# Row sums of the last four groups on TensorE in f16 halves, first slot sums ahead of the last projection, and W loaded first, in a graph-attention kernel

## The chip, the cores and the metric

The kernel runs on one core of a Trainium2 chip. The metric is the device time of one execution in microseconds, as the median of several runs. Engines: TensorE (PE), VectorE (DVE), ScalarE (ACT), GpSimd (POOL) and SyncE (SP), which here only issues loads.

## The reference

One graph-attention layer with a residual, N = 4096 nodes, 128 features:

```python
h = jnp.maximum(_layernorm(x, axis=-1), 0.0)
Wh = h @ W
s1 = Wh @ a1
s2 = Wh @ a2
e = leaky_relu(s1[:, None] + s2[None, :], negative_slope=0.2)
att = jnp.where(adj > 0, e, -9e15)
att = softmax(att, axis=1)
out = x + elu(att @ Wh)
```

`x` is [4096, 128] f32, `adj` [4096, 4096] int32 (64 MB, about 0.2% ones and the diagonal), `W` [128, 128], `a1` and `a2` [128]. A row of `adj` without any neighbour would give the plain mean of all rows of Wh; the kernel keeps that mean (`meanS`) for such rows.

## The kernel before, in words

**Idea.** exp(leaky_relu(s1+s2)) is a product of a factor of s1 and a factor of s2, one pair of factors where s1+s2 is positive and another where it isn't. So for every column node the kernel keeps two scaled rows of [Wh, 1] (a = 0 and 1, `prod`), each split into a high and a low f16 half: `Y[:, slot, a, 0:258]`. A slot is 128 nodes, 4 slots are a group, and there are 8 groups (G) and 32 slots (S). The adjacency becomes fp8 masks: `V` (edge and positive sum) and `BT` (edge and the other sign). PE then sums masks times Y for each tile of 128 rows: `sum_a` (L1127) with V into bank PA, `sum_b` (L1131) with BT into bank PB. A tile (w, b) has 32 slots in two halves; a half is 16 slots, 32 matmuls. PA and PB are each two banks used in turn by b: PA0/TP and PB0/PR.

**Head.** SP loads x; ACT's queue loads the vectors a1, a2 and W. PE spreads the vectors over all partitions (L1067), sums the squares of W (L1070) and runs matmuls on ones without use of their result between (`keep_busy`). `wa_prod` on DVE (L543) gives W a1 and W a2. DVE normalises group 0, ACT group 1; `turn_h` transposes them on PE, `store_hT` (ACT) copies with the relu.

**Ramp.** For each group w from 2: `turn_x(w)` on PE (8 matmuls: x minus mean, transposed), `store_hT(w)` on ACT, `project(w)` on PE (Wh and s1, s2), `read_s12` and `scale_rows` on DVE (into `prod`), `factors` (exp of s2) and `high` (high f16 halves) on ACT, the low halves on POOL. ACT also makes the signs of s1+s2 for the masks. `sum_rows(g)` on PE adds the rows of Wh of group g, as f32 matmuls of `prod` with the inverse factors `invf`, into `p_mean`, for g = 0 to 5. The rows of the last two groups are summed by DVE: two scalings (L779), three additions (L796, L799), and one f32 matmul (L1210).

**Group 0 of the sums.** It has its own order of the eight halves: (0,0), (1,0), (0,1), (1,1), then (2,0) and so on; r counts them. r=2 and r=3 are cut into quarters, since their second half of Y is late. The half r=4 writes PA0 and PB0 again, so `wait_for_half` makes PE wait for `sums_read`, which counts `add_sums` on DVE; those wait for `scale_sums` on ACT.

**Loop.** Groups 1 to 6 run in a hardware loop on each engine, group 7 behind it. Ahead of the loop every engine reads `flag`, which says whether the split by factors is in range, and branches. `step(w, r)` on DVE is mask_b, the next `code_edges` (int32 adjacency to edge bytes, L452), mask_a, and the end work of a tile. `group(w)` on DVE runs the steps 1 to 7 of w and step 0 of w+1.

The order on every engine is written out by hand, with semaphores: nothing schedules. Of DVE's part around the changes:

```python
dve.wait_ge(mean_summed, G - 2)
dve.wait_ge(half_summed, 1 + FIRST_ORDER.index((0, 1)))
dve.wait_ge(partB_ready, 1)
dve.tensor_scalar(meanS[:, 0:D], p_mean, 1.0 / N, None, ALU.mult).then_inc(mean_ready, 1)
add_sums(0, 0)
```

Of the kernel before, what the change touches and what calls it, by code (L numbers as in the profile page):

```python
# [6 lines left out]
def build(nc, x, adj, adjT, W, a1, a2, out):  # L7
# [7 lines left out]
    P = 128  # L15
# [54 lines left out]
    with ctx:  # L70
        def sb(name, shape, dt):
            return ctx.enter_context(nc.sbuf_tensor(name, shape, dt))

        def sem(name):
            return ctx.enter_context(nc.semaphore(name))
# [95 lines left out]

        PX = PT[:, 0, :]

        projected = [m[:, :, :].rearrange("p h (s d) -> p (h s) d", s=B // H)[:, :, 0:D + 2] for m in (PT, PJ)]
# [43 lines left out]
        mean_summed = sem("mean_summed")  # L218
        rows_step = sem("rows_step")
        last_mean_summed = sem("last_mean_summed")  # L220
# [67 lines left out]
        def part(w, r):  # L288
            return (FIRST_ORDER if isinstance(w, int) and w == 0 else ORDER)[r]

        def last_rows(k):

            return prod[:, (G - 2 + k) % RING, :, 0, 0:D]

        def per_slot(a, n):

            return a.unsqueeze(2).to_broadcast([P, B, n])
# [129 lines left out]
        def _(dve):  # L427
# [336 lines left out]
            def group(w, last):  # L764

                for r in range(1, GH):
                    step(w, r, last)
                if not last:
                    step(w + 1, 0, False)

            dve.sem_inc(sums_read, 1)
            code_edges(0, 4)
            masks(0, 4)

            dve.wait_ge(y_ready, S)
            for k in range(2):
                dve.wait_ge(prod_ready, G - 1 + k)
                dve.wait_ge(inv_ready, G - 1 + k)
                dve.tensor_tensor(last_rows(k), last_rows(k), per_slot(invf[:, G - 2 + k, :], D), ALU.mult).then_inc(rows_step, 1)  # L779
            dve.wait_ge(e_ready, 1)  # L780

            dve.wait_ge(mean_summed, G - 2)
            dve.wait_ge(half_summed, 1 + FIRST_ORDER.index((0, 1)))
# [10 lines left out]
            add_sums(0, 1)  # L794
            dve.wait_ge(rows_step, 2)
            dve.tensor_tensor(last_rows(0), last_rows(0), last_rows(1), ALU.add).then_inc(rows_step, 1)  # L796
            for k, n in enumerate((2, 1)):
                dve.wait_ge(rows_step, 3 + k)
                dve.tensor_tensor(last_rows(0)[:, 0:n, :], last_rows(0)[:, 0:n, :], last_rows(0)[:, n:2 * n, :],  # L799
                                  ALU.add).then_inc(rows_step, 1)  # L800
            code_edges(0, 6)
            masks(0, 6)
            choose_path()
            code_edges(0, 7)
            masks(0, 7)
# [5 lines left out]
            dve.wait_ge(mean_ready, 1)  # L811
            dve.scalar_tensor_tensor(meanS[:, 0:D], PX[:, 0:D], 1.0 / N, meanS[:, 0:D], ALU.mult,
                                     ALU.add).then_inc(mean_ready, 1)
            dve.wait_ge(mean_ready, 2)

            dve.wait_ge(flag_ready, 1)
# [10 lines left out]
            with dve.Else():  # L827
                dve.wait_ge(v_ready, GH + 2)
                dve.wait_ge(at_ready, GH + 1)
                dve.wait_ge(sums_read, 4)  # L830
# [68 lines left out]
        @block.scalar  # L899
        def _(act):  # L900
            for a, v in enumerate((a1, a2)):
                act.dma_start(a_row[0:1, a * D:(a + 1) * D], v.unsqueeze(0)).then_inc(a_loaded, 16)
            act.dma_start(W_sb[:, :], W[:, :]).then_inc(w_loaded, 16)

# [18 lines left out]
            def factors(g):  # L923
                act.wait_ge(s12_ready, g + 1)
                act.wait_ge(shift_ready, 3)
                if g >= RING:
                    act.wait_ge(y_ready, (g - RING + 1) * B)
                    act.wait_ge(mean_summed, g - RING + 1)
# [25 lines left out]
            store_hT(0)  # L954
            normalise(1)
            store_hT(1)
            factors(0)
            factors(1)
# [55 lines left out]
            act.wait_ge(row_stored[1], 1)  # L1014
            signs(1, 0, 10)
            act.wait_ge(e_ready, 1)
            scale_sums(0, 0, True)
            signs(1, 10, 12)
            scale_sums(0, 1, True)
            signs(1, 12, 24)  # L1020
            scale_sums(0, RT, True)
# [36 lines left out]
        def _(pe):  # L1058
# [11 lines left out]
            nc.tensor.matmul(p_ssq, ones[:, :], wsq[:, :], start=True, stop=True).then_inc(ssq_done, 1)  # L1070
            keep_busy(PJ[:, 0, :], 2)
            pe.wait_ge(ident_ready, 1)
# [22 lines left out]
            def sum_rows(g):  # L1095
# [6 lines left out]
                t.then_inc(mean_summed, 1)  # L1102

            def project(w):
                pe.wait_ge(hT_ready, w + 1)
                pe.wait_ge(wext_ready, 1)
                if w >= 2:
                    pe.wait_ge(prod_ready, w - 1)
                    pe.wait_ge(s12_ready, w - 1)
                for b in range(B):  # L1110
                    t = nc.tensor.matmul(projected[w % 2][:, b, :], hT[:, w * B + b, :], Wext[:, :], start=True, stop=True)  # L1111
                t.then_inc(wh_done, 1)
# [20 lines left out]

            turn_h(0)
            keep_busy(PJ[:, 0, :], 2)
            pe.wait_ge(hT_ready, 1)
            pe.wait_ge(warep_ready, 1)
            nc.tensor.matmul(p_s2, warep[:, 1, :], columns(0, SHIFT_COLS), start=True, stop=True).then_inc(s2_spread, 1)
            project(0)
            turn_h(1)  # L1140

            pe.wait_ge(scale_step, 3)
            zero = ident[:, :].bitcast(mybir.dt.bfloat16)[0:1, 4:5]
            nc.tensor.matmul(PB0[:, :], zero.to_broadcast([1, P]), zero.to_broadcast([1, 512]), start=True, stop=False)
            project(1)
            pe.wait_ge(negident_step, 2)

            SUMMED = {3: (0,), 4: (1,), 5: (2,), 6: (3, 4), 7: (5,)}
            for w in range(ROWS, G):
                turn_x(w)  # L1150
                if w == ROWS:
                    spread_s1(0)
                for g in SUMMED.get(w, ()):
                    sum_rows(g)
                project(w)
                if w == ROWS + 2:
                    spread_s1(1)

            def wait_for_half(w, r):
# [13 lines left out]
                pe.sem_inc(half_started, 1)  # L1173

            def group(w, first, last):
                for r in range(GH):
                    b, hf = part(w, r)
                    for j in range(HS // 2 if first and r in (2, 3) else 0, HS):
                        s = hf * HS + j
                        if not (last and r == GH - 1):  # L1180
                            sum_a(r, b, s)

                        t = sum_b(r, b, s, first and b == 0)
# [31 lines left out]
            wait_for_half(0, 0)  # L1215
            group(0, True, False)
# [85 lines left out]
```

## Time and profile before

| | |
|---|---|
| median of 3 runs | 277.33 us (276.87 to 277.87) |
| profiled execution, own time | 278.07 us |
| its span, first to last instruction | 276.4 us |
| PE busy | 265.9 us (96%) |
| DVE busy | 246.1 us (89%) |
| ACT busy | 192.5 us (70%) |
| POOL busy | 43.5 us (16%) |
| slot sums (L1127, L1131), 2048 matmuls | 272 and 273 ns each, from issue to modelled end |

A matmul's length in a row includes its way through the array, so successive ones overlap; what one costs in a stream is the distance between two starts. For the same reason the idle time shown in brackets before a matmul is shorter than the time lost against a stream without a gap. An instruction's row can stand for several (xN), and an f32 matmul is recorded as two.

### The profile page before, as it was taken

The numbers are of one execution on the slowest core, as the hardware profiler recorded it, in microseconds if no ns is written. First come the engines' busy times: TensorE is split into PE (matmuls) and PEld (weight loads), VectorE is DVE, ScalarE is ACT, GpSimd is POOL, SyncE is SP. The second block draws the span as 40 slices with busy tenths as digits, with TensorE's granted clock in tenths as the row PEclk, the third lists the DMA queues.
The fourth block names the chain that finished last, engine by engine and source line by source line (L and its number), as shares of the span: only waits on it lengthen the run. The fifth ranks groups of instructions, "written<-read, shape, count | busy, mean of one in ns | idle before, by whom it ended". The sixth has DMA issues, their size and how long they took to land.

```text
span 276.4 us, 6634 instructions
## 1 busy us (share of the span) xinstructions
PE 265.9 (96%) x2303; PEld 231.5 (84%) x2303; DVE 246.1 (89%) x501; ACT 192.5 (70%) x335; POOL 43.5 (16%) x68
## 2 busy tenths in 40 slices
PE   7999999899899999999999999999999999999991
PEld 5888988788788888888888888888888888888880
DVE  4799999999799999987999789978997899789983
ACT  2589997997999877787778777877787778001020
POOL 4389992110000100010001000100010000100000
PEclk9999999999999999999999999999999999999997
DMA  7999808089988897888788868898888878100100
GB/s 216 418 437 429 339 0 306 0 302 420 413 311 321 331 376 285 322 337 289 285 311 337 299 273 303 308 337 303 289 318 330 301 249 330 81 2 0 40 19 26
DMA packets 7527, 73.19 MB, mean 265 GB/s; under 512 B 903, under 2 KB 1557, under 8 KB 3029
## 3 DMA queue, kind: packets, MB, share of 16 engines
q1 hardware_dynamic: 6624, 69.47, 66.7%
q0 software_dynamic: 736, 3.42, 3.2%
q8 instruction: 10, 0.16, 0.2%
q10 hardware_dynamic: 148, 0.07, 0.1%
q14 instruction: 9, 0.07, 0.1%
HBM read 70.85 MB, written 2.11 MB: 264 GB/s over the span
## 4 chain that ended last, share of the span: by engine, by line
PE 81%; DVE 10%; issue 4%; DMA 2%; ACT 1%; DVEq 1%; ACTq 0%
PE PR L1131 18%; PE TP L1127 18%; PE PB L1131 18%; PE PA L1127 17%; DVE V L452 3%; DVE BT L460 2%; DMA BT<-in_W 2%; PE PB L1100 2%; PE TP L1091 2%; PE TP L1090 2%; PE PJ L1111 1%; PE PT L1111 1%; DVE V L464 1%; PE PA L1122 1%; PE PJ L1062 1%
## 5 line engine op out<-in xcount | busy, mean ns | idle before, releaser
L920 ACT ACTIVATE T_mem<-s1row,s (+1 forms) x248 | 156.2, 710 | 2.7 <-issue 2.3
L1127 PE MATMUL PA<-Y,V 128*128 128x258 f16 x512 | 115.4, 272 | 1.8 <-issue 1.0
L1131 PE MATMUL PB<-Y,BT 128*128 128x258 f16 x512 | 115.5, 273 | 0.0
L1127 PE MATMUL TP<-Y,V 128*128 128x258 f16 x512 | 113.7, 272 | 0.0
L1131 PE MATMUL PR<-Y,BT 128*128 128x258 f16 x512 | 113.6, 273 | 0.0
L452 DVE TENSOR_SCALAR V<-adj_sb 128x2048 uint8<-128x2048 int32 x64 | 78.8, 1231 | 12.9 <-PE PR L1131 8.8
L1127 PEld LDWEIGHTS PA<-Y,V 128*128 128x128 fp8e4 x512 | 50.1, 98 | 9.6 <-issue 2.3
L1127 PEld LDWEIGHTS TP<-Y,V 128*128 128x128 fp8e4 x512 | 50.1, 98 | 7.4 <-issue 0.2
L1131 PEld LDWEIGHTS PB<-Y,BT 128*128 128x128 fp8e4 x512 | 49.5, 97 | 7.5
L1131 PEld LDWEIGHTS PR<-Y,BT 128*128 128x128 fp8e4 x512 | 49.5, 97 | 7.5
L460 DVE TENSOR_TENSOR BT<-V,T_mem 128x512 int32<-128x512 int32 x62 | 42.8, 691 | 1.7 <-ACT T_mem L920 1.5
L464 DVE TENSOR_TENSOR V<-V,BT 128x512 int32<-128x512 int32 x62 | 43.2, 696 | 0.3
L418 POOL DMA_DIRECT2D out<-scratch x7 | 7.6, 1091 | 193.2 <-DVE scratch L672 193.2
L987 ACT ACTIVATE WhM<-PR,E 128x258 f32<-128x258 f32 x16 | 7.6, 472 | 24.1 <-PE PR L1131 24.0
L987 ACT ACTIVATE WhM<-PB,E 128x258 f32<-128x258 f32 x16 | 7.6, 473 | 22.4 <-PE PB L1131 22.4
L400 POOL TENSOR_TENSOR Y<-WhM,Y 128x258 f16<-128x258 f32 x28 | 21.6, 803 | 0.0
L996 ACT ACTIVATE scratch<-scratch 128x128 f32<-128x128 f32 x4 | 1.2, 310 | 15.2 <-DVE scratch L694 12.2
L374 POOL TENSOR_TENSOR rstd<-rstd,minushalf 128x4 f32<-128x4 f32 x8 | 10.1, 1268 | 0.6
L431 DVE BATCH_NORM_STATS2 stats<-x_sb 128x6 f32<-128x128 f32 x32 | 6.9, 277 | 3.6 <-DMA x_sb<-in_x 3.6
L935 ACT ACTIVATE Y<-WhM 128x1032 f16<-128x1032 f32 x8 | 8.5, 1068 | 1.7 <-DVE WhM L487 1.6
L1091 PE MATMUL TP<-negident,mv 128*128 128x128 f32 x48 | 9.3, 275 | 0.0
L1090 PE MATMUL TP<-ident,x_sb 128*128 128x128 f32 x48 | 9.3, 275 | 0.0
(131 smaller groups left out, 187.5 us busy)
## 6 DMA issues: line engine op xcount, KB each, us to landing
adj_sb<-in_adjT SPq DMA_DIRECT2D x30, 2048.0 KB, 7.8
adj_sb<-in_adjT SPq DMA_DIRECT2D x4, 1024.0 KB, 10.2
x_sb<-in_x SPq DMA_DIRECT2D x8, 256.0 KB, 4.8
out<-scratch POOLq DMA_DIRECT2D x7, 256.0 KB, 3.1
s1row<-s_rows POOLq DMA_DIRECT2D x1, 1536.0 KB, 10.7
out<-scratch SPq DMA_DIRECT2D x4, 64.0 KB, 2.2
BT<-in_W ACTq DMA_DIRECT2D x1, 64.0 KB, 4.5
BT<-in_a ACTq DMA_DIRECT2D x2, 0.5 KB
```

The lines of the kernel that those rows point to most:

```text
L374: pool.tensor_tensor(rstd[:, slots(w)], rstd[:, slots(w)], minushalf[:, slots(w)], ALU.pow).then_inc(rstd_ready, 1)
L400: pool.tensor_tensor(Y[:, g * B + b, :, C:2 * C], prod[:, g % RING, b], Y[:, g * B + b, :, 0:C], ALU.subtract).then_inc(y_ready, 1)
L452: dve.tensor_scalar(V[:, r % R, :], adj_sb[:, b, hf * HC:(hf + 1) * HC], 0.0, float(EDGE), ALU.is_gt, ALU.mult).then_inc(v_ready, 1)
L460: dve.tensor_tensor(half_words(BT, r), half_words(V, r), signs, ALU.bitwise_and).then_inc(bt_ready, 1)
L464: dve.tensor_tensor(half_words(V, r), half_words(V, r), half_words(BT, r), ALU.bitwise_xor).then_inc(at_ready, 1)
L920: act.activation(T8[:, (w + 1) % 2, s, :], s1row[:, bass.ds(w * GC, GC)], ACT.Sign, bias=s12[:, s, 1:2]).then_inc(signs_ready, count)
L935: act.activation(y_half(g, 0), prod[:, g % RING], ACT.Copy).then_inc(high_ready, 1)
L987: act.activation(partB[:, b, :], PB[b % 2][:, 0:2 * C], ACT.Copy, scale=E[:, 1, bass.ds(w * B + b, 1)]).then_inc(partB_ready, 1)
L1090: nc.tensor.matmul(TP[:, b * P:(b + 1) * P], x_sb[:, s, :], ident[:, :], start=True, stop=False)
L1091: t = nc.tensor.matmul(TP[:, b * P:(b + 1) * P], mv[:, s, 0:1].to_broadcast([P, P]), negident[:, :], start=False, stop=True)
L1127: return nc.tensor.matmul(PA[b % 2][:, 0:2 * C], fp8_slot(V, r, s % HS), Y[:, s, 0, :], start=s == 0, stop=s == S - 1)
L1131: return nc.tensor.matmul(PB[b % 2][:, 0:2 * C], fp8_slot(BT, r, s % HS), Y[:, s, 1, :], start=s == 0 and not beside, stop=s == S - 1)
```

## The change

- The rows of groups 4 to 7 (LATE = 4) leave `sum_rows` and DVE's two scalings and three additions. DVE scales their inverse factors by 2^14, limits them to 65472 and splits them into two f16 numbers (`inv16`, 128 x 16 x 2): three small instructions waiting for one another. PE multiplies Y, both halves of a = 0, by them: 16 matmuls with two columns of weights into a free bank (`sum_late_rows`), behind the half r=4. DVE copies the 2 x 258 result to `rowsum`, and two f32 matmuls over two partitions give the sum on all partitions.
- PE does the first 7 slots (14 matmuls) of the first half ahead of `project(7)`.
- ACT's queue issues the load of W ahead of a1 and a2; PE has four `keep_busy` matmuls in place of two behind the sum of squares; `factors(0)` on ACT stands ahead of `store_hT(1)`.
- ACT does 8, 2 and 14 signs of group 1 between its scalings, where it did 10, 2 and 12.
- The masks of step (1, 1) on DVE, with the coding of (1, 2), stand ahead of the read of the flag, and every turn of the loop is moved on by one step.

The core of the diff:

```diff
-            def last_rows(k):
-                return prod[:, (G - 2 + k) % RING, :, 0, 0:D]
...
+            late = invf[:, G - LATE:G, :].rearrange("p g b -> p (g b)")
+            dve.wait_ge(inv_ready, G)
+            dve.tensor_scalar(late, late, 2.0 ** 14, MAX_F16, ALU.mult, ALU.min).then_inc(pieces_step, 1)
+            dve.wait_ge(pieces_step, 1)
+            dve.tensor_copy(inv16[:, :, 0], late).then_inc(pieces_step, 1)
+            dve.wait_ge(pieces_step, 2)
+            dve.tensor_tensor(inv16[:, :, 1], late, inv16[:, :, 0], ALU.subtract).then_inc(pieces_step, 1)
...
-                for r in range(1, GH):
+                for r in range(2, GH):
                     step(w, r, last)
                 if not last:
                     step(w + 1, 0, False)
+                    step(w + 1, 1, False)
...
-            dve.wait_ge(y_ready, S)
-            for k in range(2):
-                dve.wait_ge(prod_ready, G - 1 + k)
-                dve.wait_ge(inv_ready, G - 1 + k)
-                dve.tensor_tensor(last_rows(k), last_rows(k), per_slot(invf[:, G - 2 + k, :], D), ALU.mult).then_inc(rows_step, 1)
             dve.wait_ge(e_ready, 1)
-            dve.wait_ge(mean_summed, G - 2)
+            dve.wait_ge(mean_summed, G - LATE)
...
+            dve.wait_ge(late_summed, 1)
+            dve.tensor_copy(rowsum[:, :], p_late).then_inc(rowsum_ready, 1)
...
             dve.wait_ge(mean_ready, 2)
+            step(1, 1, False)
...
+            act.dma_start(W_sb[:, :], W[:, :]).then_inc(w_loaded, 16)
             for a, v in enumerate((a1, a2)):
                 act.dma_start(a_row[0:1, a * D:(a + 1) * D], v.unsqueeze(0)).then_inc(a_loaded, 16)
-            act.dma_start(W_sb[:, :], W[:, :]).then_inc(w_loaded, 16)
...
+            factors(0)
             store_hT(1)
-            factors(0)
...
-            signs(1, 0, 10)
+            signs(1, 0, 8)
             act.wait_ge(e_ready, 1)
             scale_sums(0, 0, True)
-            signs(1, 10, 12)
+            signs(1, 8, 10)
             scale_sums(0, 1, True)
-            signs(1, 12, 24)
+            signs(1, 10, 24)
...
-            keep_busy(PJ[:, 0, :], 2)
+            keep_busy(PJ[:, 0, :], 4)
             pe.wait_ge(ident_ready, 1)
...
+            def sum_late_rows():
+                pe.wait_ge(pieces_step, 3)
+                pe.wait_ge(y_ready, S)
+                for k in range(LATE * B):
+                    t = nc.tensor.matmul(p_late, inv16[:, k, :], Y[:, S - LATE * B + k, 0, :], start=k == 0,
+                                         stop=k == LATE * B - 1)
+                t.then_inc(late_summed, 1)
...
-            SUMMED = {3: (0,), 4: (1,), 5: (2,), 6: (3, 4), 7: (5,)}
+            SUMMED = {3: (0,), 4: (1,), 5: (2,), 6: (3,)}
...
+                if w == G - 1:
+                    wait_for_half(0, 0)
+                    for s in range(EARLY):
+                        sum_a(0, 0, s)
+                        sum_b(0, 0, s, True)
                 project(w)
...
-                    for j in range(HS // 2 if first and r in (2, 3) else 0, HS):
+                    begun = (EARLY, 0, HS // 2, HS // 2)[r] if first and r < R else 0
+                    for j in range(begun, HS):
...
+                        sum_late_rows()
                     if first and r == R + 2:
-                        pe.wait_ge(rows_step, 5)
+                        pe.wait_ge(rowsum_ready, 1)
                         pe.wait_ge(mmB_ready, 1)
-                        nc.tensor.matmul(PX[:, 0:D], ones[:, :], last_rows(0)[:, 0, :], start=True,
-                                         stop=True).then_inc(last_mean_summed, 1)
+                        for k in range(2):
+                            t = nc.tensor.matmul(PX[:, 0:D], ones[0:2, :], rowsum[:, k * C:k * C + D], start=k == 0,
+                                                 stop=k == 1)
+                        t.then_inc(last_mean_summed, 1)
```

Three places in the program's order. A row is: line, instruction, what it writes<-reads, size and count.

DVE from the end of the ramp to `add_sums(0, 0)`, the read of PA that releases PE's half r=4 (the first two rows are the masks of that half), before:

```order
L460 TENSOR_TENSOR BT<-V,T_mem 128x512
L464 TENSOR_TENSOR V<-V,BT 128x512
L779 TENSOR_TENSOR WhM<-WhM,invf 128x4x128 x2
L785 TENSOR_SCALAR meanS<-PB 128x128
L638 SCALAR_TENSOR_TENSOR WhM<-PA,E,WhM 128x258
```

and now, with the three small steps that stand earlier in the same engine's row:

```order
L499 TENSOR_REDUCE stats<-s 128x4
L614 TENSOR_SCALAR invf<-invf 128x16
L616 CAST inv<-invf 128x16
L618 TENSOR_TENSOR inv<-invf,inv 128x16
L621 TENSOR_REDUCE mm<-s 128x1
...
L467 TENSOR_TENSOR BT<-V,T_mem 128x512
L471 TENSOR_TENSOR V<-V,BT 128x512
L795 TENSOR_SCALAR meanS<-PB 128x128
L653 SCALAR_TENSOR_TENSOR WhM<-PA,E,WhM 128x258
```

The two scalings of 128 x 512 are gone and three steps of 128 x 16 have come in ahead.

PE behind the half r=4 of group 0, at the f32 matmul on the extremes of s2 (mmD), before:

```order
L1127 MATMUL PA<-Y,V 128x258
L1131 MATMUL PB<-Y,BT 128x258
L1206 MATMUL PT<-mmD,ones 128x2
L1127 MATMUL PA<-Y,V 128x258
L1131 MATMUL PB<-Y,BT 128x258
```

and now:

```order
L1145 MATMUL PA<-Y,V 128x258
L1149 MATMUL PB<-Y,BT 128x258
L1231 MATMUL PT<-mmD,ones 128x2
L1118 MATMUL PJ<-Y,inv 2x258 x16
L1145 MATMUL PA<-Y,V 128x258
L1149 MATMUL PB<-Y,BT 128x258
```

Sixteen matmuls stand between r=4 and r=5.

DVE at the entry of the loop (TENSOR_LOAD reads the flag), before:

```order
L452 TENSOR_SCALAR V<-adj_sb 128x2048
L812 SCALAR_TENSOR_TENSOR meanS<-PT,meanS 128x128
L817 TENSOR_LOAD flag
```

and now:

```order
L459 TENSOR_SCALAR V<-adj_sb 128x2048
L818 SCALAR_TENSOR_TENSOR meanS<-PT,meanS 128x128
L467 TENSOR_TENSOR BT<-V,T_mem 128x512
L459 TENSOR_SCALAR V<-adj_sb 128x2048
L471 TENSOR_TENSOR V<-V,BT 128x512
L824 TENSOR_LOAD flag
```

The three instructions of step (1, 1) have moved from behind the branch to ahead of the flag.

## Rows read from the trace of the kernel before

**Rows 1.** The stages: start:end, length, busy us of each engine (instructions), granted clock, DMA.
```profile
13.65:38.31 24.66, 24.11 (x198) 22.39 (x197) 24.11 (x77) 23.45 (x44) 23.18 (x33) 1.00 0.80 340
75.00:265.00 190.00, 190.00 (x1702) 165.37 (x1701) 173.29 (x300) 129.61 (x220) 7.64 (x7) 1.00 0.72 267
```

**Rows 2.** Timeline of PE: start, length, instruction, [idle before, its releaser].
```profile
52.72 0.27 PE L1131 MATMUL PR<-Y,BT 128*128 128x258 f16 x1
54.03 0.27 PE L1127 MATMUL PA<-Y,V 128*128 128x258 f16 x1 [1.03 <-issue]
...
72.50 0.27 PE L1131 MATMUL PB<-Y,BT 128*128 128x258 f16 x1
73.57 0.27 PE L1127 MATMUL PA<-Y,V 128*128 128x258 f16 x1 [0.80 <-DVE V L464]
```

**Rows 3.** Timeline of DVE ahead of the half r=4.
```profile
52.04 1.29 DVE L779 TENSOR_TENSOR WhM<-WhM,invf 128x512 f32<-128x512 f32 x2
53.25 0.28 DVE L785 TENSOR_SCALAR meanS<-PB 128x128 f32<-128x128 f32 x1
53.45 0.48 DVE L638 SCALAR_TENSOR_TENSOR WhM<-PA,E,WhM 128x258 f32<-128x258 f32 x1
```

**Rows 4.** Timeline of DVE: its last wait for PE in the ramp.
```profile
25.22 0.17 DVE L473 TENSOR_TENSOR s<-PT,rstd 128x8 f32<-128x8 f32 x1 [0.15 <-PE PT L1111]
```

**Rows 5.** Timeline of DVE: two dependent small steps.
```profile
61.99 0.16 DVE L625 TENSOR_TENSOR ok<-ok 128x1 f32<-128x1 f32 x1
62.18 0.16 DVE L628 SCALAR_TENSOR_TENSOR ok<-exp_lim,ok 128x1 f32<-128x1 f32 x1
```

**Rows 6.** Timeline of ACT: signs ahead of the first scaling.
```profile
46.42 6.22 ACT L920 ACTIVATE T_mem<-s1row,s 128x512 int8<-128x512 f32 x10
52.55 0.46 ACT L987 ACTIVATE WhM<-PB,E 128x258 f32<-128x258 f32 x1
```

**Rows 7.** Timeline of PE: the f32 matmul on the summed rows.
```profile
65.24 0.38 PE L1210 MATMUL PT<-WhM,ones 128*128 128x128 f32 x2
65.46 0.27 PE L1127 MATMUL TP<-Y,V 128*128 128x258 f16 x1
```

**Rows 8.** Timeline of DVE at the entry of the loop.
```profile
68.04 1.22 DVE L452 TENSOR_SCALAR V<-adj_sb 128x2048 uint8<-128x2048 int32 x1
70.99 0.69 DVE L460 TENSOR_TENSOR BT<-V,T_mem 128x512 int32<-128x512 int32 x1 [1.53 <-ACT T_mem L920]
```

**Rows 9.** Timeline of the head: ACT's queue, PE, POOL, DVE.
```profile
0.87 0.79 ACTq L902 DMA_DIRECT2D BT<-in_a  x2
1.69 0.41 ACTq L903 DMA_DIRECT2D BT<-in_W  x1
...
3.53 1.22 PE L1067 MATMUL PR<-BT,ones 1*128 1x256 f32 x2
7.18 1.06 PE L1062 MATMUL PJ<-ones 128*128 128x128 f32 x4
8.03 1.06 PE L1081 MATMUL TP<-ident,scratch 128*128 128x128 f32 x4
...
5.12 1.04 POOL L374 TENSOR_TENSOR rstd<-rstd,minushalf 128x4 f32<-128x4 f32 x1
...
6.64 1.11 DVE L441 TENSOR_SCALAR scratch<-x_sb,mv,rstd 128x128 f32<-128x128 f32 x4
13.01 1.22 DVE L487 TENSOR_TENSOR WhM<-PT,WhM 128x1024 f32<-128x1024 f32 x1 [0.62 <-ACT WhM L930]
```

**Rows 10.** Chain that ended last: the landing of W (start, length).
```profile
1.69 4.52 DMA BT<-in_W
```

**Rows 11.** Timeline around the last projection: DVE, PE, DVE.
```profile
34.88 0.68 DVE L597 COPY s1row<-PA 128x512 f32<-128x512 f32 x1
...
37.31 1.16 PE L1111 MATMUL PJ<-Wext,T_mem 128*128 128x130 f32 x8 [0.50 <-ACT T_mem L915]
...
39.40 0.15 DVE L473 TENSOR_TENSOR s<-PJ,rstd 128x8 f32<-128x8 f32 x1
```

More of the change, by code:

```diff
@@ L60, in build @@
     ROWS = 2
+    LATE = 4
+    MAX_F16 = 65472.0
+    EARLY = 7
     DVE_SIGNS = 4
@@ L124, in build @@
         invf = sb("invf", [P, G, B], f32)
+        inv16 = sb("inv16", [P, LATE * B, 2], f16)
+        rowsum = scratch[0:2, 3 * GC:3 * GC + 2 * C]
         meanS = sb("meanS", [P, C], f32)
@@ L172, in build @@
         PX = PT[:, 0, :]
+        p_late = PJ[0:2, 1, 0:2 * C]
         projected = [m[:, :, :].rearrange("p h (s d) -> p (h s) d", s=B // H)[:, :, 0:D + 2] for m in (PT, PJ)]
@@ L218, in build @@
         mean_summed = sem("mean_summed")
-        rows_step = sem("rows_step")
+        pieces_step = sem("pieces_step")
+        late_summed = sem("late_summed")
+        rowsum_ready = sem("rowsum_ready")
         last_mean_summed = sem("last_mean_summed")
@@ L794, in _ @@
             add_sums(0, 1)
[L795 to L800, printed above, removed]
             code_edges(0, 6)
@@ L811, in _ @@
             dve.wait_ge(mean_ready, 1)
-            dve.scalar_tensor_tensor(meanS[:, 0:D], PX[:, 0:D], 1.0 / N, meanS[:, 0:D], ALU.mult,
+            dve.scalar_tensor_tensor(meanS[:, 0:D], PX[:, 0:D], 2.0 ** -14 / N, meanS[:, 0:D], ALU.mult,
                                      ALU.add).then_inc(mean_ready, 1)
             dve.wait_ge(mean_ready, 2)
+            step(1, 1, False)
             dve.wait_ge(flag_ready, 1)
@@ L827, in _ @@
             with dve.Else():
-                dve.wait_ge(v_ready, GH + 2)
-                dve.wait_ge(at_ready, GH + 1)
+                dve.wait_ge(v_ready, GH + 3)
+                dve.wait_ge(at_ready, GH + 2)
                 dve.wait_ge(sums_read, 4)
@@ L927, in factors @@
                     act.wait_ge(y_ready, (g - RING + 1) * B)
+                    act.wait_ge(inv_ready, g - RING + 1)
+                if RING <= g < G - LATE + RING:
                     act.wait_ge(mean_summed, g - RING + 1)
@@ L1132, in sum_b @@
                                         start=s == 0 and not beside, stop=s == S - 1)
[L1134 to L1146, printed above, removed]
-            SUMMED = {3: (0,), 4: (1,), 5: (2,), 6: (3, 4), 7: (5,)}
[L1149 to L1157, printed above, removed]
             def wait_for_half(w, r):
@@ L1173, in wait_for_half @@
                 pe.sem_inc(half_started, 1)
+            turn_h(0)
+            keep_busy(PJ[:, 0, :], 2)
+            pe.wait_ge(hT_ready, 1)
+            pe.wait_ge(warep_ready, 1)
+            nc.tensor.matmul(p_s2, warep[:, 1, :], columns(0, SHIFT_COLS), start=True, stop=True).then_inc(s2_spread, 1)
+            project(0)
+            turn_h(1)
+            pe.wait_ge(scale_step, 3)
+            zero = ident[:, :].bitcast(mybir.dt.bfloat16)[0:1, 4:5]
+            nc.tensor.matmul(PB0[:, :], zero.to_broadcast([1, P]), zero.to_broadcast([1, 512]), start=True, stop=False)
+            project(1)
+            pe.wait_ge(negident_step, 2)
+            SUMMED = {3: (0,), 4: (1,), 5: (2,), 6: (3,)}
+            for w in range(ROWS, G):
+                turn_x(w)
+                if w == ROWS:
+                    spread_s1(0)
+                for g in SUMMED.get(w, ()):
+                    sum_rows(g)
+                if w == G - 1:
[3 more added lines that the diff above has]
+                        sum_b(0, 0, s, True)
+                project(w)
+                if w == ROWS + 2:
+                    spread_s1(1)
             def group(w, first, last):
@@ L1206, in group @@
                         nc.tensor.matmul(PX[:, 0:2], ones[0:2, :], mmD[:, :], start=True, stop=True).then_inc(mm_spread, 1)
+                        sum_late_rows()
                     if first and r == R + 2:
-                        pe.wait_ge(rows_step, 5)
+                        pe.wait_ge(rowsum_ready, 1)
                         pe.wait_ge(mmB_ready, 1)
-                        nc.tensor.matmul(PX[:, 0:D], ones[:, :], last_rows(0)[:, 0, :], start=True,
-                                         stop=True).then_inc(last_mean_summed, 1)
+                        for k in range(2):
+                            t = nc.tensor.matmul(PX[:, 0:D], ones[0:2, :], rowsum[:, k * C:k * C + D], start=k == 0,
+                                                 stop=k == 1)
+                        t.then_inc(last_mean_summed, 1)
                     if not ((first or last) and r + 1 == GH):
                         wait_for_half(w + (r + 1) // GH, (r + 1) % GH)
-            wait_for_half(0, 0)
             group(0, True, False)
```

## The prediction

> **What bounds the kernel now.** I read the stages first [rows 1]. From 75 to 265 us TensorE (PE) is busy for all 190.00 us and VectorE (DVE) for 173.29. The change touches nothing in that stretch, so it can only move the moment at which PE enters it. In the ramp, 13.65 to 38.31, PE and DVE are both busy for 24.11 of 24.66 us, and shares of busy time can't tell which of them leads. So I went to the gaps of PE in order of time [rows 2]. A slot sum takes 190.00 / 1702 = 0.112 us there [rows 1]. Behind the one at 52.72 the next could start at 52.83 and starts at 54.03: 1.20 us are lost. Behind the one at 72.50 it could start at 72.61 and starts at 73.57: 0.96 us are lost. No other gap of over 0.3 us stands between 38.31 us and the end of the last sums. The end therefore goes by three things: when the first gap ends, what PE has to do behind it, and whether the second gap is there.
>
> Who ends the first gap: the half that starts at 54.03 (r=4) writes PA0 and waits until `add_sums(0, 0)` has read it. That is the DVE instruction at 53.45, 0.48 us long, so it ends at 53.93 [rows 3]. Ahead of it DVE does the two scalings of the last rows (52.04) and the mean (53.25). DVE was never idle for PE between 25.22, where it waited 0.15 us, and that place [rows 4]. So the first gap is set by a DVE chain that reaches back into the ramp. PE being early there buys nothing.
>
> **The first gap, part by part.** Removed ahead of `add_sums(0, 0)`: both L779 instructions, from 52.04 to 53.25, 1.21 us [rows 3]. Added on the same engine: the three small steps that make the f16 halves, each waiting for the one before. Dependent small steps stand 0.19 us apart (61.99 to 62.18) [rows 5]; three are 0.57, less the overlap of the first, about 0.50 us. From below they can't be less than three times 0.10, and from above the scaled row could cost what a 128x16 conversion adds, some 0.3 more. Net: 1.21 - 0.50 = 0.71 us earlier. The other input, `scale_sums(0, 0)` on ScalarE (ACT), stood at 52.55 behind ten signs of 0.62 each [rows 6]. With eight of them it stands at 51.3, ahead of the new DVE time of 52.7, so it doesn't hold; with ten it would have eaten most of the gain. So the gap ends at 54.03 - 0.71 = 53.32, and PE still waits there for 0.5 us: its earlier arrival, by seven slots of first sums ahead of the last projection and by eight f32 row sums fewer in the ramp, goes into this wait and an earlier one for the second quarters. Both edits I cost at nothing.
>
> **Behind the first gap.** PE gets sixteen matmuls of 2 x 258. Their moving side is Y, f16, 258 wide, as that of a slot sum; I take its 0.112 us: 16 x 0.112 = 1.79 us. From above the nearest row is an f32 matmul of 128 columns, 0.22 a piece (65.24 to 65.46) [rows 7], which gives 3.5; from below there is only the narrower weights, which are loaded beside the stream, so no gain. The one f32 matmul on the summed rows becomes two: + 0.22. Nothing hides these 2.01 us, since PE has no gap between 54.03 and 72.50. What DVE is relieved of behind 54.03 (the three additions L796 and L799) buys nothing either, because PE doesn't wait for it there. PE waits for the copy of the row sums before its pair, but DVE makes it about 5 us ahead.
>
> **The second gap.** DVE ends `code_edges(1, 1)`, starting at 68.04, and then needs until 70.99 for the read of the flag, the branch and the loop's entry; the masks of (1, 1) follow at 70.99 [rows 8], and PE starts at 73.57, released by the second of them (L464) [rows 2]. `step(1, 1)` now stands ahead of the flag, and DVE reaches it some 2 us earlier while PE is 1.3 us later. It may start when ACT has the last sign of group 1. Those signs now follow the scaling behind PE's half r=5, and a half is 32 x 0.112 = 3.57 us: 53.3 + 7.1 + 1.8 for the late rows + 0.4 for the small f32 matmul on the extremes and its wait (taken as twice that of [rows 7]) = 62.6, then 0.5 for the scaling and eight signs of 0.62: 68.1. With 0.7 + 1.2 + 0.7 of DVE behind it the masks end near 70.7, and PE needs them three halves behind r=5's end, plus 0.4 for the pair, at 62.6 + 10.7 + 0.4 = 73.7. The gap of 0.96 us goes. Next is the half after it, with its masks behind the branch: about 75 against a need of 77.5, so no new gap.
>
> Sum without the head of the program: -0.71 + 1.79 + 0.22 - 0.96 = +0.34 us.
>
> **The head.** Two opposite effects. (a) W is issued first and the two vectors behind it, one issue of 0.41 us later [rows 9]. PE's chain starts with the vectors, at 3.53. From there it has 1.22 us for their spread, then three keep-busy matmuls, the squared sum, and now four keep-busy matmuls in place of two, at 0.425 us each (7.18 to 8.03 for two): 1.22 + 8 x 0.425 = 4.62. The first turn would start at 3.53 + 0.41 + 4.62 = 8.56, where it started at 8.03: 0.53 later. (b) `factors(0)` ahead of `store_hT(1)` lets the first scaling on DVE (13.01, after 0.62 us of waiting) start up to 0.6 earlier. With (a) alone the ramp is late by 0.53 less the 0.15 that DVE waits for PE at 25.22: +0.4. If the vectors land as early as before, or if PE has its faster pace already in the longer warm-up, the turn starts at about 7.4, when DVE can have the first rows: W no longer holds DVE's products to 6.2, and its normalising (6.64, 1.11 long) moves up to the inverse deviations that GpSimd (POOL) has at 5.12 + 1.04 = 6.16. That is -0.6 to -0.7. I take 0 for the head, between -0.7 and +0.4: the two halves of the change at the head pull in opposite directions, and no row says which wins. DVE's chain passes all of it on to the first gap.
>
> Forecast: +0.3 us on 277.33, 277.7 us. The profiled execution took 278.07 with a span of 276.4, and the same sum gives a span of 276.7. Since the three times before lie 1.0 us apart, I call all within 0.3% (0.83 us) no change; more than that a measurement of this kernel can tell.
>
> **Rivals.**
> 1. The vectors land late. In the trace W's landing took 4.52 us from its issue at 1.69 [rows 10], while PE went on with the vectors at 3.53 [rows 9], less than 3 us from theirs. Now the vectors queue behind W's 128 rows. If they took W's 4.5 us they would land at 6.2, and PE's chain, which hangs on them, would give 6.2 + 4.62 = 10.8 for the first turn, 2.8 later, and half of that is as likely: with the +0.34, 279.1 to 280.4. It decides once the vectors land more than 1 us later than they did, past 4.5. For it: the order of issue; against it: each vector is as short as one of W's 128 rows. The Trainium skill, "DMA: Bandwidth & Descriptors", section "Queues, rings and completion order", has each DMA engine take descriptors in ring order, with no barrier between data descriptors; by that rule the vectors follow W's on the engine they share and this rival would be the case if W's packets there are late. No row here shows the two in this order.
> 2. The head comes out at its early end: -0.7, so 277.0. No change.
> 3. The row sums are a gain: if PE is not the bound from 54 to 73 us but waits on DVE, the 2.01 us are hidden and DVE's relief counts: 277.3 - 0.71 - 0.96 = 275.7. Against it: no PE gap there in 18.7 us.
> 4. The early sums push the last projection. They can't start before DVE has stored the second row of s1, at 34.88 + 0.68 = 35.56, and take 14 x 0.112 = 1.57: projection 7 may start at about 37.1, and stood at 37.31, where ACT's copy ended its wait [rows 11]. DVE wants its result at 39.40; from 38.2 on each us of delay is a us on DVE's chain up to the first gap. Price 1 us: 278.7.
> 5. The change doesn't do what it says: the halves are still needed, and nothing else is skipped at run time. I give it nothing.
>
> **How the numbers follow.** Forecast case, with the head between -0.3 and +0.4 and small errors, 0.55 (277.2 to 278.3). Rival 1: 0.16. Rival 2: 0.13. Rival 3: 0.08. Rival 4: 0.08. Faster by over 0.3%: rival 3 and a little of rival 2, 0.11. Slower: rivals 1 and 4 nearly whole and the upper edge of the forecast, 0.26. The rest, 0.63, is within 0.3%. The range reaches to rival 2 below and into rival 1 above: 276.5 to 279.0.
>
> **What would show it.** In the changed kernel's trace: a gap of PE ahead of r=4 of about 0.5 us ending 0.7 earlier than 54.03, if the head is equal; sixteen matmuls on PJ 0.11 apart right behind r=4; no gap at the loop's first halves; `step(1, 1)` on DVE ahead of the flag; ACT's `scale_sums(0, 0)` waiting for PE and no longer late. The first turn's start against 8.03 gives the head. The forecast is wrong if DVE's chain up to `add_sums(0, 0)` shrinks or grows by more than 0.7, if the sixteen matmuls run at another pace, or if PE has a new wait behind 54 us.

## The result and the profile after

| | before | changed |
|---|---|---|
| median | 277.10 us (276.68 to 277.87, 6 runs) | 280.58 us (279.76 to 280.93, 6 runs) |
| ratio | | 1.0119, 95% interval 1.0098 to 1.0140 |
| profiled execution, own time and span | 278.07, 276.4 us | 280.93, 279.3 us |

The change costs 3.5 us by the medians. The forecast was +0.3, the range ended at 279.0. The page of the changed kernel, busy time by engine and the shares of the chain that ended last:

```profile
PE 267.4 (96%) x2309; PEld 232.2 (83%) x2309; DVE 246.0 (88%) x500; ACT 192.9 (69%) x335; POOL 45.0 (16%) x68
...
PE 84%; DVE 6%; issue 4%; ACT 4%; DMA 1%; ACTq 0%; DVEq 0%
```

PE's busy time has grown by 1.5 us only, and DVE's is the same. So the loss isn't work, it is waiting or order, and it has to be looked for in the timeline. PE of the changed kernel, in order of time:

```profile
4.59 1.22 PE L1076 MATMUL PR<-BT,ones 1*128 1x256 f32 x2 [1.02 <-DMA BT<-in_a]
7.60 1.91 PE L1071 MATMUL PJ<-ones 128*128 128x128 f32 x8
9.31 1.06 PE L1090 MATMUL TP<-ident,scratch 128*128 128x128 f32 x4
11.05 1.11 PE L1172 MATMUL PR<-T_mem,warep 128*128 128x256 f32 x2
...
52.17 0.27 PE L1145 MATMUL PA<-Y,V 128*128 128x258 f16 x1 [1.20 <-DVE V L538]
...
56.11 0.27 PE L1145 MATMUL PA<-Y,V 128*128 128x258 f16 x1 [0.20 <-issue]
...
60.08 1.92 PE L1118 MATMUL PJ<-Y,inv 128*2 128x258 f16 x16
...
69.19 0.71 PE L1237 MATMUL PT<-scratch,ones 2*128 2x128 f32 x4
69.83 0.28 PE L1145 MATMUL TP<-Y,V 128*128 128x258 f16 x1
```

Against [rows 2, 9]: PE's first use of the vectors moved from 3.53 to 4.59, the first turn of h (L1090) from 8.03 to 9.31. The half r=4 starts at 56.11 where it started at 54.03: +2.08. The sixteen late matmuls take from 60.08 to 61.94, 1.86 us, and the f32 pair with its turns from 69.10 to 69.83 (a slot sum stands at 68.99), 0.73 where the single one took 0.22. No gap stands at the loop's entry. And DVE of the changed kernel, with the places that answer to [rows 3, 9]:

```profile
13.96 1.21 DVE L494 TENSOR_TENSOR WhM<-PT,WhM 128x1024 f32<-128x1024 f32 x1
15.51 0.17 DVE L477 COPY s<-PJ 128x8 f32<-128x8 f32 x1 [0.26 <-PE PJ L1129]
...
20.28 0.52 DVE L490 TENSOR_TENSOR fr<-WhM,rstd 128x8 f32<-128x8 f32 x1
...
22.06 1.67 DVE L459 TENSOR_SCALAR V<-adj_sb 128x2048 uint8<-128x2048 int32 x1
...
30.56 2.92 DVE L507 TENSOR_SCALAR T_mem<-s1row,stats 128x512 int8<-128x512 f32 x4
33.40 0.15 DVE L480 TENSOR_TENSOR s<-PJ,rstd 128x8 f32<-128x8 f32 x1
...
44.41 1.23 DVE L494 TENSOR_TENSOR WhM<-PJ,fr 128x1024 f32<-128x1024 f32 x1
...
47.66 0.15 DVE L499 TENSOR_REDUCE stats<-s 128x4 f32<-128x4 f32 x1
...
55.53 0.48 DVE L653 SCALAR_TENSOR_TENSOR WhM<-PA,E,WhM 128x258 f32<-128x258 f32 x1
```

The first scaling is 0.95 later (13.01 before), the sixth reading of s1, s2 (L480 at 33.40) is 2.77 later than its counterpart, the last scaling of the ramp (44.41) and `negate_s2(7)` (L499 at 47.66) too, and `add_sums(0, 0)` 2.08. So by the end of the ramp DVE's chain is 2.77 us late; the ramp itself, from the first to the last scaling, has grown by 1.82 us, and the head gave the rest. The same places before, which the rows ahead of the prediction didn't hold:

```profile
18.79 0.13 DVE L483 TENSOR_TENSOR fr<-WhM,rstd 128x8 f32<-128x8 f32 x1
...
20.18 1.20 DVE L452 TENSOR_SCALAR V<-adj_sb 128x2048 uint8<-128x2048 int32 x1
...
28.62 2.08 DVE L500 TENSOR_SCALAR T_mem<-s1row,stats 128x512 int8<-128x512 f32 x4
30.63 0.15 DVE L473 TENSOR_TENSOR s<-PJ,rstd 128x8 f32<-128x8 f32 x1
...
41.64 1.23 DVE L487 TENSOR_TENSOR WhM<-PJ,fr 128x1024 f32<-128x1024 f32 x1
...
44.89 0.15 DVE L492 TENSOR_REDUCE stats<-s 128x4 f32<-128x4 f32 x1
```

Three instructions of the same shape and the same work take longer after: the coding L459 at 22.06 takes 1.67 where L452 took 1.20, the small product at 20.28 0.52 where it took 0.13, and the four signs of L507 2.92 where L500 took 2.08. All are on DVE's chain; by these three it loses 1.7 us. They are not the whole of it: with the early factors the transposed rows of group 1 reach PE later, DVE waits for PE at 15.51, and its second scaling stands 2.40 us behind the first in place of 2.05 (16.36 and 15.06); with 0.19 more ahead of the next reading that makes 0.5 us, and other places give back 0.4. GpSimd at those places, in the changed kernel and then in the one before:

```profile
21.01 1.01 POOL L381 TENSOR_TENSOR rstd<-rstd,minushalf 128x4 f32<-128x4 f32 x1
21.99 3.48 POOL L407 TENSOR_TENSOR Y<-WhM,Y 128x258 f16<-128x258 f32 x4
...
30.93 3.05 POOL L407 TENSOR_TENSOR Y<-WhM,Y 128x258 f16<-128x258 f32 x4
```

```profile
19.71 1.70 POOL L374 TENSOR_TENSOR rstd<-rstd,minushalf 128x4 f32<-128x4 f32 x1
20.68 3.06 POOL L400 TENSOR_TENSOR Y<-WhM,Y 128x258 f16<-128x258 f32 x4
...
29.61 2.83 POOL L400 TENSOR_TENSOR Y<-WhM,Y 128x258 f16<-128x258 f32 x4
```

Before, DVE's coding (20.18) began ahead of GpSimd's four subtractions (20.68), and after, GpSimd was in first (21.99 against 22.06). Before, GpSimd's own small step (L374 at 19.71) was under way instead, and it was this one that took longer, 1.70 for 1.01. At the signs, GpSimd began 0.99 us behind DVE before and 0.37 behind it after. This is a reading of two traces; the experiments below ask whether it is the cause.

The account of the 3.43 us between the last sums' starts on PE (268.47 and 271.90): DVE late by 2.77 at the end of the ramp, first gap -0.69, late matmuls +1.86, the pair +0.51, second gap -0.96; these make 3.49. Against the forecast's sum of +0.34 that is 3.15 more, and 2.77 of it is the first number, which I had taken as 0. The spans differ by less, 2.9 us, as the last store landed 0.5 us sooner behind the last sums in the changed kernel's execution (279.3 - 271.90 against 276.4 - 268.47). These are two single executions; the medians say 3.5.

### The profile page after: what moved, and what is told of

It reads as the page before. It is cut to its first block, busy times and chain, and to the rows that moved or that the text cites. A ratio compares the mean times of both kernels' runs of the same rounds, so it can differ in the third digit from the quotient of the medians.

```text
span 279.3 us, 6641 instructions
## 1 busy us (share of the span) xinstructions
PE 267.4 (96%) x2309; PEld 232.2 (83%) x2309; DVE 246.0 (88%) x500; ACT 192.9 (69%) x335; POOL 45.0 (16%) x68
## 4 chain that ended last, share of the span: by engine, by line
PE 84%; DVE 6%; issue 4%; ACT 4%; DMA 1%; ACTq 0%; DVEq 0%
PE PA L1145 20%; PE PB L1149 20%; PE PR L1149 20%; PE TP L1145 20%; PE PJ L1071 1%; ACT T_mem L927 1%; DVE T_mem L507 1%; DMA BT<-in_a 1%; ACT Y L944 1%; DVE fr L490 1%; ACT WhM L939 1%; DVE V L459 1%; PE PT L1129 1%; PE PJ L1118 1%; ACT T_mem L922 1%
## 5 line engine op out<-in xcount | busy, mean ns | idle before, releaser
L459 DVE TENSOR_SCALAR V<-adj_sb 128x2048 uint8<-128x2048 int32 x64 | 79.2, 1238 | 14.4 <-PE PR L1149 9.9
L407 POOL TENSOR_TENSOR Y<-WhM,Y 128x258 f16<-128x258 f32 x28 | 23.3, 866 | 0.0
L381 POOL TENSOR_TENSOR rstd<-rstd,minushalf 128x4 f32<-128x4 f32 x8 | 8.9, 1114 | 0.6
```

What stands on the lines that cost most here:

```text
L381: pool.tensor_tensor(rstd[:, slots(w)], rstd[:, slots(w)], minushalf[:, slots(w)], ALU.pow).then_inc(rstd_ready, 1)
L407: pool.tensor_tensor(Y[:, g * B + b, :, C:2 * C], prod[:, g % RING, b], Y[:, g * B + b, :, 0:C], ALU.subtract).then_inc(y_ready, 1)
L459: dve.tensor_scalar(V[:, r % R, :], adj_sb[:, b, hf * HC:(hf + 1) * HC], 0.0, float(EDGE), ALU.is_gt, ALU.mult).then_inc(v_ready, 1)
```

## The experiments

Times are medians; the kernel before, on the same chips, took 277.06 to 277.16 us in these comparisons. My theory after the result, A: the head and what it does to the ramp cost about 2.8 us, what came in behind the ramp 0.65.

**e1, vectors first again.** The changed kernel with

```diff
-            act.dma_start(W_sb[:, :], W[:, :]).then_inc(w_loaded, 16)
             for a, v in enumerate((a1, a2)):
                 act.dma_start(a_row[0:1, a * D:(a + 1) * D], v.unsqueeze(0)).then_inc(a_loaded, 16)
+            act.dma_start(W_sb[:, :], W[:, :]).then_inc(w_loaded, 16)
```

> The changed kernel with the two vectors loaded ahead of W again; four keep-busy matmuls and the early factors stay. Theory A (the load order made the head late: PE's first use of the vectors stood at 4.59 us, 1.06 later than before): that use is back at 3.5 us, the first turn starts at about 8.9 (before 8.03, after 9.31), the time falls from 280.6 to 278.6 to 279.5. Theory B (what came in behind the ramp is the loss, 2 us and more, and the head is a by-product): the time stays within 0.5 of 280.6. Theory C (two more keep-busy matmuls are the loss): no change beyond 0.5 either.

Measured: 279.36 us, ratio to before 1.0085 (1.0071 to 1.0098). Of the 3.5 us 1.2 go with the load order. The first turn stood at 8.09, not at 8.9. It came 4.43 us behind the use of the vectors at 3.66, where the changed kernel needed 4.72: 0.3 by a faster pace of PE. The rest is that I had counted from the trace before, in which W was late (see e3).

**e2, the whole head as before.** Load order, two keep-busy matmuls, and `factors(0)` behind `store_hT(1)`; all else as changed.

> The changed kernel with the whole head as before: vectors first, two keep-busy matmuls, factors(0) behind store_hT(1). Early sums, late rows on PE, signs and step (1, 1) stay. Theory A (the head gave about 2.8 of the 3.4 us): 277.6 to 278.1, with PE's half r=4 starting near 53.3 to 53.4 and the last sums 0.6 to 0.7 us later than in the kernel before. Theory B (the loss is behind the ramp): above 279.5.

Measured: 277.71 us, 1.0025 (1.0015 to 1.0036), a time within the expectation. PE of this kernel at the first turn and at the two places where it waits for DVE:

```profile
7.41 1.06 PE L1090 MATMUL TP<-ident,scratch 128*128 128x128 f32 x4
...
48.77 0.27 PE L1145 MATMUL PA<-Y,V 128*128 128x258 f16 x1 [1.19 <-DVE V L538]
...
52.71 0.27 PE L1145 MATMUL PA<-Y,V 128*128 128x258 f16 x1 [0.20 <-issue]
```

The edits behind the ramp cost 0.6 us, as against 0.34 forecast. The head costs 2.9. Theory B falls. The places missed, though: r=4 stands at 52.71 and not near 53.3, and the last sums start where they did in the trace before (268.50 against 268.47), not 0.6 later. The reason is in the trace before, whose first turn at 8.03 was itself 0.6 us late (see e3).

**e3, W first alone**, in the kernel before (the diff of e1 the other way).

> The kernel before with W loaded ahead of the vectors and nothing else. Theory A: PE's use of the vectors moves from 3.53 to about 4.6 us; the sum of squares no longer waits for W, so the first turn starts near 8.4 to 8.5 against 8.03; with what the ramp adds 277.6 to 279. If the load order is harmless alone: 277.1 within 0.4.

Measured: 277.92 us, 1.0035 (1.0025 to 1.0045): +0.84. PE, the vectors' spread and the first turn:

```profile
4.62 1.21 PE L1067 MATMUL PR<-BT,ones 1*128 1x256 f32 x2 [1.05 <-DMA BT<-in_a]
...
8.48 1.06 PE L1081 MATMUL TP<-ident,scratch 128*128 128x128 f32 x4
```

Both stand where expected. The vectors are used 1.1 us later, and the first turn is 0.45 later than 8.03, but 1.07 later than in e2 (7.41), where W came early. What W's place was worth I had read from one execution. In e2, with the vectors first, ACT could square W at

```profile
4.45 0.31 ACT L913 ACTIVATE BT<-BT 128x128 f32<-128x128 f32 x1 [1.04 <-DMA BT<-in_W]
```

where the trace before had 6.23 (its landing, 1.69 + 4.52, is in [rows 10]). In the eight other traces with the vectors first it was between 4.42 and 5.90; in the four with W first between 4.05 and 4.13. So the late W of the shown trace was the latest seen, and in e2 PE got to the sum of squares at 6.13 in any case, against 6.59 with the late W. The head of that one execution was slow, and a comparison of traces with it understates what the changed head costs.

**e4, two keep-busy matmuls**, in the changed kernel.

```diff
-            keep_busy(PJ[:, 0, :], 4)
+            keep_busy(PJ[:, 0, :], 2)
             pe.wait_ge(ident_ready, 1)
```

> The changed kernel with two keep-busy matmuls behind the sum of squares as before, W still first. Theory A: the first turn starts 0.85 us earlier than 9.31, at 8.46, and the time falls by 0.8 to 1.3, to 279.3 to 279.8. Theory C (the two are the loss): down to 278. Rival D (the two keep TensorE's pace up and pay for themselves): the same time or longer than 280.6.

Measured: 279.90 us, 1.0100 (1.0084 to 1.0115): 0.7 less than the changed kernel, with the first turn at 8.56 for 9.31. The intervals of the two kernels overlap (1.0098 to 1.0140 for the changed one), so the size is uncertain; nothing points to a gain from the two matmuls, as rival D had it.

**e5, early factors alone**, in the kernel before.

```diff
             normalise(1)
+            factors(0)
             store_hT(1)
-            factors(0)
             factors(1)
```

> The kernel before with factors(0) ahead of store_hT(1) on ACT and nothing else. Theory F (the early factors cost: the three kernels with them, the changed one, e1 and e4, need 33.7 us on DVE from the first scaling to negate_s2(7), the three without need 31.9): the first scaling starts at about 12.4, 0.6 earlier than 13.01, but negate_s2(7) at about 46.1 against 44.89, and the time is 277.1 + 1.25 = 278.3. Theory G (the early factors help, as I forecast, and the slower ramps come of the moved head or the fewer row sums): 276.5 to 277.1.

Measured: 278.16 us, 1.0035 (1.0023 to 1.0047): +1.1. DVE of this kernel: the first scaling, the coding and signs that had grown, and the last scaling of the ramp:

```profile
11.80 1.21 DVE L487 TENSOR_TENSOR WhM<-PT,WhM 128x1024 f32<-128x1024 f32 x1
...
19.94 1.67 DVE L452 TENSOR_SCALAR V<-adj_sb 128x2048 uint8<-128x2048 int32 x1
...
28.45 2.92 DVE L500 TENSOR_SCALAR T_mem<-s1row,stats 128x512 int8<-128x512 f32 x4
...
42.31 1.22 DVE L487 TENSOR_TENSOR WhM<-PJ,fr 128x1024 f32<-128x1024 f32 x1
```

**e6, factors late** in the changed kernel, the same diff backwards.

> The changed kernel with factors(0) back behind store_hT(1); W first and four keep-busy matmuls stay. Theory F: 280.6 - 1.25 = 279.3, with DVE's way from the first scaling to negate_s2(7) back at 31.9 us. Theory G: 280.6 or more.

Measured: 279.55 us, 1.0081 (1.0066 to 1.0096): 1.0 less than the changed kernel, with intervals that barely part. The same four places:

```profile
14.02 1.22 DVE L494 TENSOR_TENSOR WhM<-PT,WhM 128x1024 f32<-128x1024 f32 x1 [0.65 <-ACT WhM L939]
...
21.19 1.20 DVE L459 TENSOR_SCALAR V<-adj_sb 128x2048 uint8<-128x2048 int32 x1
...
29.64 2.09 DVE L507 TENSOR_SCALAR T_mem<-s1row,stats 128x512 int8<-128x512 f32 x4
...
42.66 1.22 DVE L494 TENSOR_TENSOR WhM<-PJ,fr 128x1024 f32<-128x1024 f32 x1
```

Theory F holds in both directions. With early factors the way from the first to the last scaling is 42.31 - 11.80 = 30.51 us, without 42.66 - 14.02 = 28.64. This goes for every trace taken with GpSimd's subtractions: 30.45 to 30.51 in the four with early factors, 28.63 to 28.65 in the eight without. In the four, GpSimd's subtractions begin 0.07 to 0.08 us ahead of the coding that takes 1.67; in the eight, some 0.5 behind it, and it takes 1.20. The edit brings the first scaling forward by 0.7 us (it follows the reading of group 0's s1, s2 by 0.86 in e5, by 1.56 before) and loses nearly three times as much behind it. It does so although it touches only ACT.

**e7 and e8, GpSimd's subtractions left out.** The low halves of Y for groups 0 to 6 are set to zero in place of being computed, in e7 with the old order of factors and in e8 with the early one:

```diff
-                    pool.tensor_tensor(Y[:, g * B + b, :, C:2 * C], prod[:, g % RING, b], Y[:, g * B + b, :, 0:C],
-                                       ALU.subtract).then_inc(y_ready, 1)
+                    pool.memset(Y[:, g * B + b, :, C:2 * C], 0.0).then_inc(y_ready, 1)
```

> The kernel before, with GpSimd's 28 subtractions (the low f16 halves of Y for groups 0 to 6) replaced by memsets of the same places to zero: that part of the computation is left out, so GpSimd is nearly idle in the ramp. It is the base for the next kernel. Theory P (DVE and GpSimd hold each other up in the ramp): DVE's coding of edges and signs take their undisturbed 1.20 and 1.66 us everywhere, and the time falls by 1 to 2 us, to 275 to 276. Without such contention: 277.1.

> The same, with factors(0) early as well (the low halves are left out here too). Theory P (the early factors cost because they shift DVE against GpSimd's subtractions): the cost of 1.25 us is gone, this kernel takes the same time as e7 or up to 0.6 less. Theory Q (they cost through ACT's or PE's order, with GpSimd no part in it): again 1.2 us above e7.

Measured: e7 276.57 us, 0.9984 (0.9969 to 0.9999), e8 276.39 us, 0.9974 (0.9957 to 0.9991). First and last scaling of e7, then of e8:

```profile
12.29 1.23 DVE L486 TENSOR_TENSOR WhM<-PT,WhM 128x1024 f32<-128x1024 f32 x1 [0.66 <-ACT WhM L929]
...
40.15 1.22 DVE L486 TENSOR_TENSOR WhM<-PJ,fr 128x1024 f32<-128x1024 f32 x1
```

```profile
12.50 1.21 DVE L486 TENSOR_TENSOR WhM<-PT,WhM 128x1024 f32<-128x1024 f32 x1
...
40.27 1.22 DVE L486 TENSOR_TENSOR WhM<-PJ,fr 128x1024 f32<-128x1024 f32 x1
```

The cost of the early factors is gone: 1.1 us with the subtractions, -0.2 without. The way through the ramp shows it too, 27.86 us in e7 and 27.77 in e8, where the subtractions made 1.87 us of difference. Theory P holds against Q: without GpSimd's subtractions ACT's new order costs nothing on balance. It is a balance, for e8 too has its second scaling 2.40 us behind the first (e7 2.05), and makes it good with a first coding of 1.33 us where e7's took 1.85. But the first half of the expectation for e7 missed: it gained 0.5 and not 1 to 2 us, and its three codings beside the memsets took 1.64 to 1.90 us. A memset of 258 f16 values took 0.27 us in some groups of four and 0.54 in others, against 0.63 to 0.87 for a subtraction, and DVE still went slower beside it. So e7 lightens GpSimd's load and changes its times, but doesn't free DVE of it. What is shown: the cost needs GpSimd's subtractions. That the order of arrival of the two engines decides it, coding by coding, is my reading: it agrees with all twelve traces, but no run moved GpSimd alone.

**e9, late rows in PE's waits.** The kernel of e2, with

```diff
+                        sum_late_rows(0, (LATE - 1) * B)
+                    if first and r == R - 1:
+                        sum_late_rows((LATE - 1) * B, LATE * B)
...
-                        sum_late_rows()
```

twelve matmuls behind the transposes and four behind r=3; the first twelve wait only for the rows of groups 4 to 6.

> The kernel of e2 (the change with the head as before) with the sixteen matmuls of the late rows moved: twelve (groups 4 to 6) behind the transposes, where PE waited 1.36 us between starts for DVE's second quarters, and four (group 7) behind the half r=3, where it waited 0.36. Theory A (the matmuls cost their whole length only because they stood where PE had no gap): 277.7 - 1.65 = 276.1, 1.0 us faster than the kernel before. Rival: the moved matmuls push r=2 or wait for Y themselves and the gap stays: 277 to 277.7.

Measured: 276.31 us, 0.9971 (0.9951 to 0.9991). PE:

```profile
47.53 1.48 PE L1118 MATMUL PJ<-Y,inv 128*2 128x258 f16 x12
48.94 0.28 PE L1146 MATMUL PA<-Y,V 128*128 128x258 f16 x1
...
52.62 0.60 PE L1118 MATMUL PJ<-Y,inv 128*2 128x258 f16 x4
53.15 0.28 PE L1146 MATMUL PA<-Y,V 128*128 128x258 f16 x1
```

The twelve end where DVE's second quarters let PE go on (48.94; in e2 48.77), the four push r=4 from 52.71 to 53.15. So 1.4 of the 1.86 us are hidden, and the kernel is 0.8 us faster than the one before.

**e10, step (1, 1) and the signs alone**, in the kernel before.

> The kernel before with step (1, 1) ahead of the flag on DVE and the signs 8, 2, 14 on ACT, nothing else. My forecast's term: the gap of PE at 72.50 to 73.57 goes and nothing takes its place: 277.05 - 0.96 = 276.1. Rival: the gap moves to the half behind, (1, 2), whose masks now stand right behind the branch, since here PE is not 1.3 us later: 276.6 to 277.1.

Measured: 276.15 us, 0.9965 (0.9952 to 0.9978): -1.0, as forecast for this term. In its trace no gap of PE over 0.3 us is left behind the one ahead of r=4. It is as fast as e9 with a small part of its edits.

**e11, four keep-busy matmuls alone**, in the kernel before.

> The kernel before with four keep-busy matmuls in place of two behind the sum of squares. The first turn starts two matmuls of 0.425 us later, at about 8.9, unless TensorE's pace has risen by then: 277.05 + 0.85 = 277.9 at the slow pace, 277.4 if they run partly at the fast one. A gain (below 276.8) would mean that the earlier pace pays for them.

Measured: 277.67 us, 1.0009 (0.9992 to 1.0027). By the medians +0.5, by the interval it can't be told from no change; inconclusive alone. In its trace the first turn stands at 8.27 and the keep-busy pair behind it, four matmul records, takes 0.61 us where it took 1.06 in the kernel before. The fair comparison is e2, where W was early as well: its first turn stood at 7.41 and its first scaling at 12.39, here 8.27 and 13.16. So the two matmuls cost their 0.86 us up to the first turn, and 0.1 of it was won back by the first scaling.

**e12, no early sums.** The kernel of e2 with EARLY = 0.

> The kernel of e2 without the seven slots of first sums ahead of project(7). Forecast's term: they are worth nothing, since PE waits for DVE at r=2 and r=4 in any case: 277.7 within 0.3, with PE's wait ahead of r=2 shorter by what it came earlier. Rival: they are worth up to 0.5 us, as PE's work behind r=1 then ends later than DVE's quarters: 278.2. Or they cost DVE something by moving projection 7: 277.2.

Measured: 277.75 us, 1.0031 (1.0015 to 1.0047), against 277.71 with them. Seven slots of sums ahead of the last projection are worth nothing: without them r=2 starts at 48.79 (with them 48.77) and r=4 at 52.73 (52.71). PE's wait for DVE ahead of r=2 is only shorter, 0.14 us in place of 1.35.

One edit at a time, on the kernel before: W first +0.8, early factors +1.1, two keep-busy matmuls +0.5 (not clear of zero), the rest +0.6 (e2). That is 3.0 of the 3.5 us; from the changed kernel backwards the same edits are worth 1.2, 1.0, 0.7. The half microsecond between 3.0 and 3.5 is not assigned; it is about the width of the intervals.

## Why the prediction was wrong, step by step

- **What bounds.** Right: the end went by DVE's chain up to `add_sums(0, 0)`, by PE's work behind it, and by the gap at the loop. It was this chain that carried the head's loss to the end in full.
- **The first gap.** Right: 0.69 us less from the end of the ramp on, forecast 0.71. The three small steps took 0.50. PE's arrival early was worth nothing, as forecast (e12 for the early sums).
- **Behind the gap.** Too small: the sixteen matmuls 1.86 for 1.79, and the pair 0.51 for 0.22. I had priced the second matmul and not its turn from and to the slot sums.
- **The second gap.** Right: 0.96 gone, nothing in its place; alone it gives 1.0 (e10).
- **The head is the step that failed**: "I take 0 for the head, between -0.7 and +0.4". It was 2.9 us (changed kernel against e2). Three parts. (a) "W is issued first and the two vectors behind it, one issue of 0.41 us later": PE used them 1.06 later. The chain of the changed kernel has the second vector's own landing:

```profile
1.90 2.64 DMA BT<-in_a
```

It landed at 4.54. With the vectors first both were there by 3.53 [rows 9]. Rival 1 named this mechanism with its threshold (past 4.5: it was 4.59) and priced it at 1.4 to 2.8 us. Alone it cost 0.8 (e3), so the mechanism came, but below its price; the rest of the 2.9 us is (b) and (c). By the Trainium skill, "DMA: Bandwidth & Descriptors", "Queues, rings and completion order", each engine takes descriptors in ring order. The late landing agrees with it, 4.59 and 4.62 against 3.53.

(b) `factors(0)` ahead: I forecast up to 0.6 gained, from the one wait that it removes. The wait went, for 0.7 (e5), and the ramp grew by 1.87 us (e5 against e6, 1.82 between the two shown kernels). "DVE's chain passes all of it on to the first gap" takes DVE's instructions as of fixed length. They were not: the same codings and signs took 1.20 or 1.67 and 2.08 or 2.92 us, and an edit on a third engine chose between them. Neither the sum nor a rival had this, though [rows 1] had GpSimd busy for 23.18 of the ramp's 24.66 us beside DVE.

(c) The keep-busy matmuls: priced at 0.85, and cost 0.5 to 0.7 by the medians, neither clear of the noise.
- **W's landing.** I took 6.21 as what the kernel does. It was one draw; the rest lay 0.3 to 1.8 earlier.
- The mechanisms of rivals 3 and 4 didn't appear: PE had no hidden slack behind 54 us, and projection 7 (at 40.14, its counterpart before at 37.31) was read in time: DVE's reading at 42.16 had no wait ahead of it.

## What to carry to other kernels

An edit on one engine can change the length of another engine's instructions: where VectorE and GpSimd work side by side on a chain, compare rows of the same shape for different lengths (1.20 before and 1.67 us after for the same coding here) and put the swing, not zero, into the range. Here added TensorE work was nearly free where TensorE waited and cost its full length elsewhere (the same sixteen matmuls 0.44 us or 1.86), so look for the waits first and put the work there. Before a load is moved to the front, look at the smaller loads that it overtakes, and at more than one trace for when it really lands.

## What the runs showed of the hardware

- The way through the ramp on DVE took one of two values, 28.6 or 30.5 us, in twelve traces with the same DVE instructions there, and only the early factors chose between them.
- With a load of 64 KB issued ahead of two vectors of 512 bytes on the same queue, PE used the vectors at 4.52 to 4.69 us in four traces, and at 3.49 to 3.80 in the ten with the vectors first, though the first vector's issue moved only from 0.87 to 1.33.
- DVE's coding was slower beside GpSimd's memset of the low halves too (1.64 to 1.90 us for 1.20 in e7), though a memset reads nothing.
- TensorE's pace in the warm-up rose at different times, while the granted clock of the profile is 1.00 for every microsecond from 2 to 13 in both kernels: only the rows' lengths show the pace. In the changed kernel four matmul records ahead of the spread over the partitions at 11.05 took 1.06 us, and this spread, 0.95 us to the next start, was slow too; in e1 the four turns at 8.09 took 0.60 in place of 1.06. PE was at work from its first matmuls on in both, with a wait of 1.02 us for the vectors in the changed kernel ahead of 4.59. What decides it wasn't tried.
